# Sparse graph attention on one core: search distance 13, split record scatters, a new order on the GpSimd and DMA queues

### What is the reference?

```python
h = jnp.maximum(_layernorm(x, axis=-1), 0.0)
q = h @ Wq.T + bq
k = key @ Wk.T + bk
v = value @ Wv.T + bv
scores = jnp.einsum('nd,md->nm', q, k) / 4096 ** 0.5
adj_scores = scores * adj
adj_scores = jnp.where(jnp.abs(adj_scores) < 1e-05, -1e9, adj_scores)
out = x + (softmax(adj_scores) @ v) @ Wm.T + bm
```

### Which lines change?

The search runs 13 tiles ahead, which moves a group's ranking from steps 4, 12 and 20 to steps 3, 11 and 19. In GpSimd's queue the eight scatters of a group go four to a step, the load of the sorted records stands first in the step after them, rstd of job j + 2 is made behind the first three slot gathers of that job (before, rstd of job j + 1 stood first in the step), and the x gather stands last. A value load waits for three more masks' words than before. SyncE issues a weight load behind each of masks 1 to 4. TensorE sums two value chunks instead of four, and those behind the product of wv and wmT, ahead of the first ranking; VectorE reads the first product after tile 4 instead of 3. `jobs` uses AHEAD too: job 19 joins those whose slots are all added up by VectorE but one.

```diff
--- before.py
+++ after.py
@@ -31,7 +31,7 @@
 RING = 24
 X_RING = 7
 DIAGS = 12
-AHEAD = 12
+AHEAD = 13
 VECTOR_SLOTS = 2
 LATE_VECTOR_SLOTS = 16
 
@@ -86,6 +86,7 @@
     KEYS = SEGMENTS * TOP * BYTES
     SCAN = 2 * SEGMENTS + 3
     assert D == W and T % GROUP == 0 and T > 2 * GROUP and CELLS <= P
+    HALF = 3
     jobs = make_jobs(T, lambda j: VECTOR_SLOTS if j + AHEAD < T else LATE_VECTOR_SLOTS)
 
     with ExitStack() as ctx:
@@ -437,17 +438,22 @@
                     sp.wait_ge(mask_checked, t - 1)
                 sp.dma_start(mask[t % 2][:, :], adj[bass.ts(t, P), :]).then_inc(mask_in[t % 2], 16)
 
+            def load_weight(name, src, arrived):
+                sp.dma_start(raw[name], src.rearrange("(k p) n -> p k n", p=P)).then_inc(arrived, 16)
+
             load_mask(0)
             for i, src in enumerate((bq, bk, bv)):
                 sp.dma_start(bias_cols[:, i, :], src).then_inc(weights_in, 16)
-            for name, src in (("wq", wq), ("wk", wk)):
-                sp.dma_start(raw[name], src.rearrange("(k p) n -> p k n", p=P)).then_inc(weights_in, 16)
             load_mask(1)
-            sp.dma_start(raw["wv"], wv.rearrange("(k p) n -> p k n", p=P)).then_inc(late_weights_in, 16)
+            load_weight("wq", wq, weights_in)
             load_mask(2)
-            sp.dma_start(raw["wmT"], wmT.rearrange("(k p) n -> p k n", p=P)).then_inc(late_weights_in, 16)
+            load_weight("wk", wk, weights_in)
+            load_mask(3)
+            load_weight("wv", wv, late_weights_in)
+            load_mask(4)
+            load_weight("wmT", wmT, late_weights_in)
             sp.dma_start(bm_wide[:, :], bm.partition_broadcast(P)).then_inc(late_weights_in, 16)
-            for t in range(3, T):
+            for t in range(5, T):
                 load_mask(t)
             for b in range(X_RING):
                 sp.wait_ge(out_stored[b], 16 * len(range(b, T, X_RING)))
@@ -502,10 +508,10 @@
                     in_offset=bass.IndirectOffsetOnAxis(ap=sorted_record[:, job.tile, s:s + 1], axis=0),
                     bounds_check=N - 1, oob_is_err=False).then_inc(edges_in[position], 16)
 
-            def gather(j):
+            def gather(j, slots):
                 if j < T:
                     wait_once(sorted_in, "sorted_in", 16 * (jobs[j].group + 1))
-                    for s in range(jobs[j].cap):
+                    for s in range(jobs[j].cap)[slots]:
                         gather_slot(jobs[j], s)
 
             def gather_x(j):
@@ -530,9 +536,9 @@
                         in_=x_t[b][:, :], in_offset=None,
                         bounds_check=N - 1, oob_is_err=False).then_inc(out_stored[b], 16)
 
-            def scatter_records(g):
+            def scatter_records(g, half):
                 pool.wait_ge(place_made, g + 1)
-                for t in range(g * GROUP, (g + 1) * GROUP):
+                for t in range(g * GROUP + half * GROUP // 2, g * GROUP + (half + 1) * GROUP // 2):
                     nc.gpsimd.indirect_dma_start(
                         out=records, out_offset=bass.IndirectOffsetOnAxis(ap=place[:, t:t + 1], axis=0),
                         in_=record[:, t, :], in_offset=None,
@@ -544,7 +550,7 @@
                     nc.gpsimd.tensor_tensor(rstd[:, j:j + 1], var_eps[:, j:j + 1], half[:, :], ALU.pow).then_inc(rstd_made, 1)
 
             def load_values(i):
-                pool.wait_ge(words_made, i + 1)
+                pool.wait_ge(words_made, i + 4)
                 if i >= 4:
                     pool.wait_ge(values_summed, i - 3)
                 nc.gpsimd.dma_start(value_chunk[i % 4], kv[i * W:(i + 1) * W, D:2 * D].rearrange("(k p) n -> p k n", p=P)
@@ -557,24 +563,27 @@
 
             for i in range(J):
                 load_values(i)
-            scatter_records(0)
+            scatter_records(0, 0)
+            scatter_records(0, 1)
             load_sorted(0)
             for j in range(3):
                 gather_x(j)
-            gather(0)
-            make_rstd(0)
-            gather(1)
+            for j in range(2):
+                gather(j, slice(0, HALF))
+                make_rstd(j)
+                gather(j, slice(HALF, None))
             for j in range(T):
-                make_rstd(j + 1)
+                for g in range(1, GROUPS):
+                    if j == rank_step_of(g) + 2:
+                        load_sorted(g)
                 store_out(j - 3)
+                for g in range(1, GROUPS):
+                    if 0 <= j - rank_step_of(g) < 2:
+                        scatter_records(g, j - rank_step_of(g))
+                gather(j + 2, slice(0, HALF))
+                make_rstd(j + 2)
+                gather(j + 2, slice(HALF, None))
                 gather_x(j + 3)
-                for g in range(1, GROUPS):
-                    if j == rank_step_of(g):
-                        scatter_records(g)
-                gather(j + 2)
-                for g in range(1, GROUPS):
-                    if j == rank_step_of(g):
-                        load_sorted(g)
             store_out(T - 3)
             store_out(T - 2)
             store_out(T - 1)
@@ -887,7 +896,7 @@
             for t in range(GROUP):
                 search(t)
                 decode(t)
-                if t == 3:
+                if t == 4:
                     read_scores_weights()
             classify(0)
             read_totals(0)
@@ -1030,15 +1039,15 @@
                 last = nc.tensor.matmul(p_shift[:, C:C + 1], wide[0][:, k * P:(k + 1) * P], bias_cols[:, 1, k:k + 1],
                                         start=(k == 0), stop=(k == C - 1))
             last.then_inc(products, 1)
-            for i in range(4):
-                sum_values(i)
             pe.wait_ge(late_weights_in, 48)
             product_of("wv", "wmT", True)
             pe.wait_ge(products_read, C + 1)
             spread_bias(1, "wmT").then_inc(products, 1)
+            for i in range(2):
+                sum_values(i)
             sum_totals(0)
             sum_ranks(0)
-            for i in range(4, J):
+            for i in range(2, J):
                 sum_values(i)
             pe.wait_ge(values_summed, J)
             pe.sem_inc(products, 1)
```

### Where does the old version spend its time?

The page is one execution under the profiler, slowest core; times in us unless marked ns, Lnnn a source line. Parts: engine busy times, 40 slices in busy tenths (PEclk is TensorE's granted clock), DMA queues, the critical chain, the costliest instruction groups (busy, mean ns, idle before and its releaser), DMA issues. The chain is left out here.

```text
span 643.5 us, 6199 instructions
## 1 busy us (share of the span) xinstructions
PE 490.3 (76%) x1456; PEld 248.7 (39%) x1472; DVE 443.8 (69%) x1530; ACT 390.8 (61%) x580; POOL 324.6 (50%) x366
## 2 busy tenths in 40 slices
PE   1989582458899938998999388979996992649970
PEld 0454241224445424444454234444543551324530
DVE  5548587399939766899497659994845557788730
ACT  4679885798679838886789279967322431113210
POOL 2000043776370847766607577656177775584110
PEclk9989977679799878888999779979996997679996
DMA  9999988999874559998855699985125873574000
GB/s 342 397 391 381 382 297 267 347 400 362 300 273 184 202 174 364 427 371 312 294 197 207 221 362 415 370 290 167 63 69 179 294 263 99 171 225 159 33 34 18
DMA packets 42343, 165.77 MB, mean 258 GB/s; under 512 B 12710, under 2 KB 13222, under 8 KB 38208
## 3 DMA queue, kind: packets, MB, share of 16 engines
q0 software_dynamic: 35008, 93.77, 42.1%
q1 hardware_dynamic: 7296, 71.57, 28.9%
HBM read 185.10 MB, written 8.67 MB: 301 GB/s over the span
## 5 line engine op out<-in xcount | busy, mean ns | idle before, releaser
L500 POOL DMA_INDIRECT ring<-in_kv,sorted_record x184 | 189.6, 1031 | 96.1 <-issue 48.7
L973 PE MATMUL bank<-w_out,ctxT 128*128 128x512 f32 x256 | 142.5, 709 | 28.2 <-ACT ctxT L626 28.1
L593 ACT ACTIVATE words<-mask,one_bias 128x4096 uint8<-128x4096 f32 x32 | 118.4, 3700 | 16.4 <-DMA mask<-in_adj 16.4
L949 PE MATMUL bank<-w_scores,hT 128*128 128x512 f32 x256 | 119.4, 611 | 10.6 <-ACT hT L621 10.6
L750 DVE CUSTOM_DVE_ANT_0 product<-ring,q_t 128x512 f32<-128x512 f32 x184 | 116.8, 694 | 9.2 <-DMA ring<-in_kv,sorted_record 8.3
L600 ACT ACTIVATE sign_junk<-mask 128x4096 uint8<-128x4096 uint32 x32 | 115.2, 3601 | 0.0
L986 PE MATMUL bank<-ring,diag 128*128 128x512 f32 x198 | 90.4, 593 | 0.3 <-ACT diag L647 0.3
L973 PEld LDWEIGHTS bank<-w_out,ctxT 128*128 128x128 f32 x256 | 55.3, 227 | 90.2 <-issue 62.6
L949 PEld LDWEIGHTS bank<-w_scores,hT 128*128 128x128 f32 x256 | 48.4, 195 | 74.2 <-issue 53.8
L678 DVE MAX8 cand<-words 128x8 uint32<-128x256 uint32 x128 | 44.8, 412 | 37.8 <-ACT words L593 37.8
L536 POOL DMA_INDIRECT records<-record,place x32 | 33.3, 1041 | 62.9 <-DVE place L726 54.4
(11 more groups left out here) (123 smaller groups left out, 636.2 us busy)
## 6 DMA issues: line engine op xcount, KB each, us to landing
mask<-in_adj SPq DMA_DIRECT2D x32, 2048.0 KB, 9.8
ring<-in_kv POOLq DMA_DIRECT2D x8, 1024.0 KB, 8.4
ring<-in_kv,sorted_record POOLq DMA_INDIRECT x184, 6.2
ring<-in_wq SPq DMA_DIRECT2D x1, 1024.0 KB, 8.6
ring<-in_wk SPq DMA_DIRECT2D x1, 1024.0 KB, 10.7
ring<-in_wv SPq DMA_DIRECT2D x1, 1024.0 KB, 18.6
ring<-in_wmT SPq DMA_DIRECT2D x1, 1024.0 KB, 17.2
records<-record,place POOLq DMA_INDIRECT x32
```

What stands on the lines that cost most here:

```text
L500: nc.gpsimd.indirect_dma_start(out=ring[:, position, :], out_offset=None, in_=kv, in_offset=bass.IndirectOffsetOnAxis(ap=sorted_record[:, ...
L593: nc.scalar.activation(words[t % 2][:, :].bitcast(U8), mask[t % 2][:, :], ACT.Relu, scale=EXACT, bias=one_bias[:, :], accum_out=ones_sum[: ...
L949: nc.tensor.matmul(p_proj[j % 2][:, :], hT[:, c, :], w_scores[:, c, :], start=(c == 0), stop=(c == C - 1))
L973: nc.tensor.matmul(p_out[:, :], ctxT[:, c, :], w_out[:, c, :], start=(c == 0), stop=False)
```

### What were the times without the change?

| | |
|---|---|
| time, median of 3 | 648.36 us |
| profiled execution, own time | 645.25 us |
| its span | 643.5 us |
| mean granted TensorE clock | 0.882 |
| busy: PE, DVE, ACT, POOL | 490.3, 443.8, 390.8, 324.6 us |
| DMA share, 0 to 40 and 40 to 80 us | 0.97, 0.99 |
| DMA share, 80 to 120 and 120 to 160 us | 0.85, 0.97 |
| DMA share, 200 to 240 and 240 to 280 us | 0.51, 0.98 |
| moved | 165.77 MB, mean 258 GB/s |

### What was predicted before the run?

The main loop was taken as bound in turns, by DMA (share 0.98) and by a chain waited for at group starts (0.51). Gains of 21 + 4 less 9 at the start made 16 us less: 632 us, range 618 to 648.

### Did it help?

Change in run time: +16.6%.

The changed kernel takes 755.85 us, the median of four runs (754.7 to 758.28), against 648.94 us before: the ratio is 1.166 with a 95% interval of 1.162 to 1.170. It is 106.9 us slower.

What follows compares the result with a forecast made beforehand.

Steps and rivals of the forecast that it cites:

- the sum: Whole kernel: 21 us from group starts plus 4 from rstd waits minus 9 at the start, 16 us less, 632 us.
- the strongest way to slower: Main loop: x gather last stands behind slots waiting for TensorE, ScalarE waits 5 us in about four steps; about 665 us.
- The slower case: Heavy-step x waits, start at 14 us, group starts giving back only 10, some rstd waits kept: about 665 us; slower 0.16.
- 21 us for three starts: Three group starts: earlier places bring the first x sooner, 7 us of each start counted as gained.
- 4 for rstd: VectorE's rstd waits, 28.1 us over the run: rstd made behind three slots stops being late, gaining 4 us.
- the 9 to 12 foretold: Three group starts: the chain to the first x should end 9 to 12 us earlier at each.
- The late first search: Start: the second weight matrix, now behind mask 2, also delays the first search; the start is taken at 9 us.
- the thirteenth tile: Start: searched in the wait before the scatters, it gives nothing back of the 9 us.

### Why was the prediction wrong?

The prediction was 632 us, with a range of 618 to 648, and the kernel took 755.85 us, 106.9 more than before. The runs split the difference into three parts. They add up to 107.4 us, within the noise: the kernel before, measured beside each of the three, took 648.4 to 649.6.

| part | predicted | measured |
|---|---|---|
| earlier ranking, split scatters, rstd between slots: alone in the kernel before | -25 us | -15.8 us (632.65 against 648.44) |
| order of the loads and sums at the start: added to that | +9 us | +16.2 us (648.82 against 632.65) |
| x gather last in a step: added to both | 0 in the sum | +107.0 us (755.85 against 648.82) |

**The main cause is the x gather placed last in GpSimd's step.** Put back alone, it takes the changed kernel from 755.85 to 648.82 us; moved alone in the kernel before, it makes 649.6 into 727.0 us (one run). It closes a ring of waits through queues that each run in order: the x gather of job j + 3 stands behind the slot gathers of job j + 2; these wait for ring slots that TensorE frees when it weighs job j; that weighing stands behind an output product that waits for ScalarE's ctxT copy; and that copy stands, in ScalarE's queue, behind the normalization that waits for the x of job j + 2. In the changed kernel ScalarE waited 194.6 us for x instead of 58.8, TensorE 150.6 us for ctxT instead of 28.1, GpSimd 113.6 us for weighed slots instead of 35.3, and a turn of the ring in the first heavy steps took 26.3 us. The same x gather also stood behind the scatters of the ranking step, which wait for VectorE's places: 11.0 us of GpSimd at the second group's ranking, and 10.4 us of ScalarE for the x behind them. With the x gather first in the step, the same x is asked for ahead of that step's scatters and slots. By the order of the queues the way back to an earlier x then goes over two jobs instead of one; it is longer, not gone, and ScalarE still waited 47.7 us for x.

**The step that failed** is the sum, which held nothing for the x gather placed last, though the prediction named that path as the strongest way to slower. There it was priced as ScalarE waiting "5 us in each of about four" steps. Both numbers were taken as if each wait were a delay that happens once and is then over. But what waits for x feeds the weighing that releases the next x, so the wait renews itself: ScalarE waited in four to six of the eight jobs of every group, 22 times in all and up to 17.2 us. The queue order alone said that the path comes back: it can be followed in the code, from the x gather through the slot's release and ScalarE's order to the x gather before. Its size could not be read there. The slower case was also added up wrongly: four waits of 5 us, 14 us at the start and 10 us given back are 24 us more than 648, or 672, and not the 665 that was named. The chance of slower, 0.16, was too small for a path that was seen.

**The group starts.** That earlier places shorten the waits for x at a group's start, and that rstd stops being late, was right; 21 us for three starts and 4 for rstd were too many. With these parts alone the places of the second group came 9.7 us earlier (198.2 instead of 207.9), within the 9 to 12 foretold. The first x gather came only 5.6 us earlier (226.0 instead of 231.6), because the way from the first scatter to it had grown from 23.7 to 27.8 us: half of the scatters now stand a step later, behind a job's other gathers. And ScalarE came to that x no earlier than before (235.2 and 235.0 us), having stood 5.3 us for the x of the job before. The third and fourth group's first x was normalized 2.9 and 6.6 us earlier, the last job's 12.4 us. So the three starts gave about 7 us together and not 21, by these two traces, and the rest came in the last group, behind all the starts; which part of the change makes that rest was not separated. Waits for x fell from 58.8 to 36.7 us and for rstd from 28.1 to 1.8; of these 48.4 us of waiting 15.8 came out at the end.

**The start.** Its direction was right and its size was not: 16.2 us instead of 9. It was argued that the scatters come near 97 and the first x gather near 118 us, since the words of the eleventh mask may begin near 92. They began at 101.8, the first scatter followed at 106.9 and the x gather at 128.4. The mechanism was only half right. Value loads did hold the scatters: the places were ready at 88.0 us. But released from the later masks' words, they brought the first x gather only 5.6 us forward, and the kernel gained 2.4 us with the x gather in front, hardly more than the noise, and nothing measurable with it last. The last four value loads then wait for value sums, the first of them 36.6 us, since the change had TensorE sum the first chunk only at 79.8 us, behind the product of wv and wmT; with the old order it did so at 40.5. TensorE was late for two reasons that the runs don't separate: the value sums stand behind that product, and wk, on which the first product waits, is issued at 17.7 instead of 3.5 us, behind a mask that waits for ScalarE. The late first search, which the prediction also named, cost little by itself: VectorE began it 13.7 us later and had the places only 2.0 us later. That the thirteenth tile costs nothing was right: with the old start and 13 tiles the first q_t, the read of the first job's q, is at 127.9 us, against 128.6.

**rstd between the slots.** It was counted as a gain only. With the x gather last it was also a loss: GpSimd stood 52.1 us for var_eps with the rest of the slots and the next x gather behind it, and with rstd made as before the kernel took 738.86 us, 17.0 less. With the x gather first it is one of the parts that together gained 15.8 us; its own share was not measured.

A longer x load is not the cause. In the changed kernel an x gather takes 4.1 us from issue to landing (the median of 32), in the kernel before 4.2. That is short against waits of 12 to 13 us: the x came late because it was asked for late. The Trainium skill, "DMA: Bandwidth & Descriptors", section "Anatomy of one DMA — SWDGE (gpsimd) path", gives a fixed cost of about 2.0 us and 436 GB/s; an estimate from that page for the 256 KB of an x tile is 2.6 us. The trace has 4.1 us, which decides here. The same section states that a DMA's wait on a semaphore is held by the issuing sequencer; the trace agrees, with GpSimd standing 16.7 us in front of one slot gather while the x gather stood behind it.

### What carries over to other kernels?

Before an operation is moved later in an engine's queue, follow everything it then stands behind to what releases it, and on through the queues of the other engines; if the path comes back to the operation of the job before, the cost can be paid on job after job, not once. Loads with a buffer free belong in front of loads that wait for a buffer in the same queue. A bundle of changes can hold a gain and a loss many times its size: here 15.8 us gained, 16.2 and 107.0 lost, and only the runs with one part undone tell which is which.

### What did the runs show of the hardware?

The changed kernel and the one with the x gather alone put back differ in that one line. TensorE's mean granted clock was 0.831 in the first and 0.887 in the second, its busy time 500.8 and 496.9 us. An output product is eight matmuls. In the changed kernel one that began after 13.9 us of waiting took 5.42 us, at a granted clock of 0.67, and one after 11.0 us took 6.07 us, at 0.60; in the 16 us ahead of each TensorE had been busy for 2.1 and 5.0 us. In the other kernel the same eight matmuls took 3.67 us at a granted clock of 1.00; in the 12 us ahead of them TensorE had been busy for 9.6. A granted clock of 1.00 is the upper of the engine's two levels (2.4 GHz); at 0.67 and 0.60 a part of the stretch ran at the lower one (1.2 GHz). The last line shows that a long wait right before is not needed: in the kernel with the x gather put back, too, output products took 5.40 us after waits of 1 to 2 us. First the stretch of the 5.42 us in the changed kernel (columns: stretch, its length, busy us of PE, PEld, DVE, ACT, POOL with counts, granted clock, DMA share, GB/s), then two output products of the other kernel:

```profile
181.00:186.40 5.40, 5.39 (x9) 2.28 (x10) 5.40 (x19) 5.03 (x7) 0.00 (x0) 0.67 0.95 346
```

```profile
167.79 3.67 PE L982 MATMUL bank<-w_out,ctxT 128*128 128x512 f32 x8 [0.38 <-ACT ctxT L635]
...
286.26 5.40 PE L982 MATMUL bank<-w_out,ctxT 128*128 128x512 f32 x8 [1.20 <-ACT ctxT L635]
```

So a ring of waits can cost a second time, in a slower engine when a wait is over. Here that share is within the 107.0 us and was not measured apart; TensorE's busy time differs by 3.9 us between the two kernels.
